# Value tile 6's products around the two transposes of z, and the split of W1's third block ahead of the expert loop

## The diff under test

TensorE: the first product of value tile 6 stands ahead of the first transpose of z, the second between the two transposes, the third and the bias behind them. W1's block 2 is cast on ScalarE and subtracted on GpSimd ahead of the loop, where turn 0 did it before; turns 1 to 13 are as they were.

```diff
@@ gpsimd
                 low_ctx_v(EARLY)
+                low_w1(2)
                 for f in range(FB):
                     if f + 1 < TT:
                         low_ctx(f + 1)
                     if f + 1 < TT - EARLY:
                         low_ctx_v(EARLY + f + 1)
-                    if f + 2 < FB:
+                    if 1 <= f < FB - 2:
                         low_w1(f + 2)
@@ scalar
                 high_ctx_v(EARLY)
+                high_w1(2)
                 abs_sum(0)
@@
-                    if f + 2 < FB:
+                    if 1 <= f < FB - 2:
                         high_w1(f + 2)
@@ tensor
                 v_product(5)
-                for j in range(QT):
-                    pe.wait_ge(z_s, QT + j + 1)
-                    z_transpose(ACC[:, j, :], j, zp_s)
-                v_product(6)
+                v_high_by_high(6)
+                pe.wait_ge(z_s, QT + 1)
+                z_transpose(ACC[:, 0, :], 0, zp_s)
+                v_high_by_low(6)
+                pe.wait_ge(z_s, QT + 2)
+                z_transpose(ACC[:, 1, :], 1, zp_s)
+                v_low_by_high(6)
+                v_bias(6)
                 pe.wait_ge(sl0_s, 1)
```

## What the kernel has to compute

```python
x = x + _L0_xattn_ref(_layernorm(x), ctx)     # 8-bit products with ctx, blocks of 128
x = x + _L0_ffn_ref(_layernorm(x), Wr, br, W1, b1, W2, b2, A1, B1, A2, B2)
#   probs = softmax(z @ Wr + br); w, idx = top_k(probs, 2)
#   a = gelu(z @ W1 + b1 + 2 * (z @ A1_e.T) @ B1_e.T)      for each of the two experts
#   out = mix @ W2 + b2 * sum(w) + adapters of the second layer
x = x + _L1_xattn_ref(_layernorm(x), ctx, Wq, bq, Wkv, bkv, Wp, bp)
#   q = z @ Wq + bq; k, v = ctx @ Wkv + bkv   (16 heads of 32; q, k, v rounded to 8 bits)
x = x + _L1_ffn_ref(_layernorm(x), w1, g1, w2, g2)
```

## The kernel as it stood

| | before |
|---|---|
| median of 3 runs | 358.48 us |
| the profiled execution: its own time | 357.92 us |
| span of the profile, core 2 (the slowest; all: 352.5 to 356.2) | 356.2 us |
| TensorE busy in the span | 313.4 us (88%) |
| VectorE busy | 282.1 us (79%) |
| ScalarE busy | 223.8 us (63%) |
| GpSimd busy | 181.7 us (51%) |
| mean granted clock, by core | 0.99 to 1.0 |

### Profiler output for the unedited kernel

The page is one execution under the profiler, slowest core; times in us unless marked ns, Lnnn a source line. Parts: engine busy times, 40 slices in busy tenths (PEclk is TensorE's granted clock), DMA queues, the critical chain, the costliest instruction groups (busy, mean ns, idle before and its releaser), DMA issues. The chain is left out here.

```text
span 356.2 us, 6423 instructions; the slowest of 8 cores (352.5 to 356.2 us)
## 1 busy us (share of the span) xinstructions
PE 313.4 (88%) x2307; PEld 225.8 (63%) x2325; DVE 282.1 (79%) x538; ACT 223.8 (63%) x354; POOL 181.7 (51%) x241
## 2 busy tenths in 40 slices
PE   1989799799999997999999999768878888898986
PEld 0657587588787786787778644236656656575435
DVE  1979967189547678599999886999999999965882
ACT  2563547436675464564655542399999999976851
POOL 2753875446544444465656213677766786332310
PEclk9999899989999999999999999999999999999999
DMA  7999902144444561236244859929999991100001
GB/s 199 347 306 236 218 26 70 50 118 152 129 133 164 192 206 62 74 84 224 106 130 181 272 220 302 231 68 238 299 302 288 279 319 45 61 2 2 0 1 61
DMA packets 19652, 56.96 MB, mean 160 GB/s; under 512 B 2594, under 2 KB 3618, under 8 KB 18596
## 3 DMA queue, kind: packets, MB, share of 16 engines
q1 hardware_dynamic: 19328, 56.01, 52.0%
q10 hardware_dynamic: 292, 0.53, 0.5%
HBM read 55.88 MB, written 0.66 MB: 159 GB/s over the span
## 5 line engine op out<-in xcount | busy, mean ns | idle before, releaser
L991 POOL TENSOR_TENSOR f_ffn_low<-f_ffn,f_w_high 128x512 fp32r<-128x512 f32 x32 | 48.6, 1520 | 63.5 <-ACT f_w_high L1166 63.5
L460 DVE CUSTOM_DVE_ANT_0 d_scores<-d_ps,key_scales_bcast 128x1024 f32<-128x1024 f32 x64 | 75.3, 1216 | 0.7 <-issue 0.6
L389 ACT ACTIVATE d_steps<-d_scores,d_bias,query_scales 128x2048 uint16<-128x2048 f32 x32 | 67.2, 2099 | 6.1 <-POOL d_bias L342 6.0
L626 PE MATMUL d_ps<-key_stepsT,query_stepsT 128*128 128x512 bf16 x113 | 35.2, 382 | 12.4 <-DVE d_max L460 10.7
L646 PE MATMUL d_pp<-identb,d_steps 128*128 128x128 bf16 x512 | 35.3, 219 | 4.1 <-DVE d_stepsT L490 3.3
L646 PEld LDWEIGHTS d_pp<-identb,d_steps 128*128 128x128 bf16 x512 | 29.2, 97 | 7.2 <-DVE d_stepsT L490 4.5
L991 POOL TENSOR_TENSOR f_ctx_split_v<-ctxT,f_ctx_split_v 128x512 fp32r<-128x512 f32 x16 | 22.2, 1389 | 16.6 <-ACT f_ctx_split_v L1166 16.6
L656 PEld LDWEIGHTS d_po<-value_steps,d_stepsT 128*128 128x128 f16 x512 | 20.6, 96 | 14.0 <-DVE d_stepsT L490 2.9
L1306 ACT ACTIVATE f_gelu<-f_ph,f_bias 128x256 f32<-128x256 f32 x16 | 7.6, 474 | 32.6 <-PE f_ph L1708 32.6
L1614 PE MATMUL f_kp<-f_wk_low_high,f_ctx_split 128*128 128x512 f32 x64 | 25.9, 405 | 0.0
L381 ACT COPY d_stepsT<-d_pp 128x512 uint32<-128x512 uint32 x41 | 22.8, 588 | 4.7 <-PE d_pp L646 4.6
(11 more groups left out here) (308 smaller groups left out, 827.1 us busy)
## 6 DMA issues: line engine op xcount, KB each, us to landing
key_scales_bcast<-s_sk_early SPq DMA_DIRECT2D x16, 768.0 KB, 9.0
f_ffn<-in_ffn SPq DMA_DIRECT2D x16, 640.0 KB, 5.3
values_and_weights<-in_w1T SPq DMA_DIRECT2D x8, 512.0 KB, 6.6
values_and_weights<-in_w2T SPq DMA_DIRECT2D x8, 512.0 KB, 7.1
key_scales_bcast<-s_sk_late SPq DMA_DIRECT2D x16, 256.0 KB, 9.7
weight_blocks<-in_w2T SPq DMA_DIRECT2D x4, 1024.0 KB, 13.1
ctxT<-in_ctxT SPq DMA_DIRECT2D x3, 1024.0 KB, 12.5
ctxT<-in_w1T SPq DMA_DIRECT2D x2, 1024.0 KB, 6.9
```

Source lines behind the costliest of these rows:

```text
L389: act.activation(PI[:, j, :], S[:, j, :], ACT.Exp, bias=nb[:, w, j:j + 1], scale=c["sq"][:, t, head:head + 1], accum_out=rs[:, w % 2, j:j ...
L460: dve.tensor_tensor_reduce(S[:, j, h * HALF:(h + 1) * HALF], PS[:, u % 2, :], SK[:, SLOT_OF[head % RING], h * HALF:(h + 1) * HALF], 1.0, - ...
L626: last = pe.matmul(PS[:, h, q * 512:(q + 1) * 512], Q[:, t, head // HG, head % HG, :], K[:, head // HG, at:at + 512], start=True, stop=True)
L991: return eng.tensor_tensor(out.bitcast(F32R), x, y, ALU.subtract)
```

## On the chip

New time over old: 0.9888, so faster.

| | before | after |
|---|---|---|
| median | 358.48 us | 354.8 us |
| ratio | | 0.9888, 95% interval 0.9853 to 0.9923 |
| the profiled execution: its own time | 357.92 us | 354.89 us |
| spans of its eight cores | 352.5 to 356.2 us, mean 354.0 | 349.3 to 353.2 us, mean 351.1 |
| TensorE busy on the slowest core | 313.4 us | 314.7 us |

The change takes 3.7 us off the median, 4.0 us (1.1%) by the ratio; the interval of the ratio, 0.8 to 1.5%, has 1% inside it. The ratio leaves out one slow run on each side, 374.93 us before and 373.44 us after, the latter with four cores at a granted clock of 0.92. The forecast was 352.7 us, 2.1 us too low, inside its range.

The account below looks back on a forecast made before the run. TensorE was taken to set the pace from 30 to 170 us. Terms of 2.75, 2.2 and 1.3 us gave 6.2 us off 358.5; with a little taken off the gain, the forecast was 352.7 us, range 351.0 to 356.0.

Parts of the forecast that it names:

- TensorE sets the pace, so waits removed there reach the end: From 30 to 170 us the other engines wait for TensorE, and its own waits are few.
- 2.2 us of waiting at W1's block 2: At W1's block 2, TensorE's 2.18 us wait for the block's low part goes.
- 1.3 us of half clock in that block: W1's block 2: its twelve matmuls take 1.4 us as in other turns, not 2.73, saving 1.3 us.
- 2.75 us at the transposes of z: Tile 6 and z's transposes run at full clock; the logits start near 41.7, not 44.46 us: 2.75 us earlier.
- The earlier cast and subtraction fall into idle stretches of ScalarE and GpSimd.: W1's block 2, split ahead of the loop: idle engines take the work, so its wait and slow clock go, 3.5 us.
- way to the other side: Half clock stays through tile 6, GpSimd's subtraction delays VectorE at the masks, attention starts at an unmoved transfer: 359 us.
- less a little: Unsized deduction from the 6.2 us sum for what a later wait takes back.

## Afterwards

### Why the prediction was right in sign and 2.1 us too low

**The main cause of the gain.** TensorE no longer waits for the low part of W1's block 2. On all eight cores the distance from the loop's first adapter to that block fell from 10.91 to 8.96 us, 1.95 us, the largest term. The block's half clock, 0.78 us on a typical core, went with the wait; 0.99 us came from the new order of TensorE at z; 0.95 us was lost again at the masks. The early split alone, without the new order of tile 6, made the kernel 1.9 us faster (ratio 0.9947); the new order alone, without the early split, 1.6 us (0.9955). The two add up to 3.5 us, beside 4.0 us for the whole change, and the intervals allow both numbers; but each of the two kernels had most of its cores at full clock in W1's block 2, a gain that can be had only once.

**TensorE sets the pace, so waits removed there reach the end.** Right. From the end of the expert loop on, TensorE's timeline is as long as before (154.3 us), and inside the loop nothing took the gain back: from value tile 11 to the last adapter it took 127.4 us, where it had taken 128.6, with over 1.7 us between the cores of one execution.

**2.2 us of waiting at W1's block 2.** Right but for a remainder: 1.95 of 2.18 us, as 0.22 us of waiting for the gelu that frees the bank came to light behind it.

**1.3 us of half clock in that block.** Right in kind, too large for a typical core. Before, the twelve matmuls took between 1.52 us (cores 1 and 3) and 2.73 us (cores 2 and 6), median 2.27; after, 1.49 us at most on every core: 0.78 us. The granted clock on core 2 was 0.50 from 70.5 us, after a stretch of 3.5 us in which TensorE was busy for 1.36, while core 1 read 1.00 after the same gap. In the three kernels without that wait (the whole change, the early split alone, and the whole change with the subtraction held) the block ran at full clock on all 24 cores profiled; in the two with it, on nine of 16. The Trainium skill ("TensorE: Matmul & The Clock Gate", section "Part 1: The HAM clock gate") says that the clock falls to 1.2 GHz after idling and that the monitor that sets it runs free, not in step with the kernel; the two levels and the spread between cores with the same program agree with that, and no run here tests the rule behind it.

**2.75 us at the transposes of z.** This step failed. The forecast started from both idle gaps (0.98 and 1.29 us) and 1.5 us of half clock, as the profile's slowest core, number 2, showed them, and kept 2.75 us of their 3.8 as the gain. Core 2's stretch from tile 5's bias to the logits took 8.38 us; on the other seven cores it took 5.87 to 5.91, with one gap of 1.3 us and no slow clock. After the change it takes 4.90 us, so the typical gain is 0.99 us. On core 2 alone it fell by 3.5 us between the two profiled executions, more than the forecast: the size was wrong because one core stood for all. What made core 2 different was a late transfer: the cast of Wk waited 3.53 us for it, GpSimd's subtraction of Wk then ran beside the first half of z on VectorE, and that took 1.44 us in place of 0.54; the 0.90 us between them are most of the gap of 0.98 us. The 1.3 us gap that all cores had ends with the second half of z, 1.48 us long beside another subtraction. By these rows both waits at z held the same collision that the change then added at the masks, and the forecast didn't read it there. At z this is read from the traces and not shown, as no run took the subtraction away there.

The time of the kernel is that of the slowest core, so removing a gap behind which the clock may fall can be worth more than the typical 0.99 us. Over more runs than the profiled ones (the 16 of the kernel before that were measured beside the experiments, and the four after that enter the ratio) the mean span of a core fell from 353.8 to 351.0 us, 2.8 us, and the slowest core's from 356.6 to 352.9 us, 3.7 us. So the typical core explains 2.8 us, and about 0.9 us is that the slowest core came nearer to the mean. How much of that is the clock at z and how much the clock at W1's block 2 isn't known.

**"The earlier cast and subtraction fall into idle stretches of ScalarE and GpSimd."** True, and not enough: this step failed too. GpSimd was idle there, but VectorE wasn't, and an instruction on one of them can hold up the other. The added subtraction starts right behind another on GpSimd, and VectorE's two diagonals (the ratio of the experts' weights times the identity, which TensorE needs ahead of the loop) took 2.50 to 2.53 us in place of 1.5 (0.48 where no subtraction ran beside them). TensorE waited 1.1 to 1.4 us for them, and the stretch from the masks to the first adapter grew from 1.45 to 2.40 us: 0.95 us given back. With the subtraction held on GpSimd until the diagonals were done, the stretch was 1.45 us again; the kernel took 354.11 us (ratio 0.9903, beside 0.9888), so the 0.95 us shows in the trace and not in the time. With the early split alone the stretch was 2.27 us; with the new order alone, 1.46. So the added subtraction is what lengthens it. The forecast had named this collision as part of its way to the other side, and put no time on it in the sum. The Trainium skill ("SBUF — State Buffer", section "SBUF: two separate sides") says that VectorE and GpSimd share a pair of ports as an exclusive lock, held for a whole instruction, which VectorE needs in its two-port modes or, against a GpSimd instruction that reads SBUF, with two inputs in SBUF. The trace agrees: the first diagonal ended 0.1 us after the first subtraction and the second 0.1 us after the second, and with the subtraction held, a copy from PSUM beside it kept its 0.42 us. No run here looks at the ports themselves.

**The sum.** Forecast 2.75 + 2.2 + 1.3 = 6.2 us, less a little. For a typical core it was 0.99 + 1.95 + 0.78 - 0.95 = 2.8 us, less than half, and 3.7 us in the median of the kernel. That the forecast came within 2.1 us is in part luck: 0.9 us of the gain came from the slowest core's distance to the others, which no term of the sum was worked out for.

**What stays open.** With the new order alone the kernel gained 1.6 us, where z gives 0.99. In its profiled execution seven of eight cores ran W1's block 2 at full clock (1.47 to 1.52 us) although the wait ahead of it was still 2.2 us; before the change two did. That is 0.75 us for the median core, and 0.99 + 0.75 is close to 1.6. But over its ten runs the mean span fell by 1.2 us only, from 353.8 to 352.6, and the mean granted clock rose only from 0.993 to 0.995. Whether the new order shifts the clock at W1's block 2, or that one execution was chance, wasn't tried.

### What to carry to other kernels

Before a duration enters a sum, read the same stretch on every core: what one core alone shows, here a second gap behind a late transfer and half clock behind that, belongs in the range and not in the sum. Work that moves to an idle stretch of GpSimd has to be laid beside VectorE's timeline as well; where VectorE has instructions on the critical path there, the moved one can be ordered behind them with a semaphore that exists anyway, which gave back 0.95 us of the trace here, though no time that the runs could tell. An instruction that takes three times as long as its twin, as z's halves do (0.54 and 1.48 us), is the place to look. A removed wait is worth its length less what the next wait in line shows, here 1.95 of 2.18 us.

### What the runs showed of the hardware

- VectorE instructions with all operands in SBUF came out late beside a GpSimd subtraction of 128x512, 0.1 to 0.3 us after its end: two 128x128 products with a scalar took 0.48 us with none beside them, 1.46 to 1.50 us beside one and 2.50 to 2.53 us beside two in a row, and the 128x512 normalization of z took 0.54 us with none and 1.44 to 1.53 us beside one. That the subtraction is the cause was tested for the products alone. Each subtraction at the masks took 1.25 to 1.32 us. A VectorE copy from PSUM beside the subtraction kept its 0.42 us.
- On TensorE, of eight cores that ran the same program, with the same 2.2 us gap, between the starts of W1's block 2 and of the tile behind it two took 1.52 us and six between 1.87 and 2.73, with a granted clock between 0.79 and 0.50 in it. A wait is a fixed loss and behind it, on some cores, a loss of clock of up to 1.2 us.
